# One-slot pauses between projection tiles, and a later value product for local-band slots, in an eight-core transformer block

**Trace summary.** How to read it: one execution, slowest core, us unless ns; L and a number is a source line. 1 busy time by engine, 2 the same in 40 slices (tenths; PEclk the granted TensorE clock), 3 DMA queues, 4 the chain that set the end, 5 groups by cost and what they waited for, 6 DMA issues and landing times.

```text
span 2675.4 us, 43330 instructions; the slowest of 8 cores (2663.7 to 2675.4 us)
## 1 busy us (share of the span) xinstructions
PE 2408.0 (90%) x17616; PEld 1329.6 (50%) x17616; DVE 603.8 (23%) x1344; ACT 518.9 (19%) x864; POOL 138.8 (5%) x261
## 2 busy tenths in 40 slices
PE   0267999999999999987999999999999999999999
PEld 0235666666666666653444444444444444444444
DVE  4433333333333333321541011011011010000000
ACT  1321333333333333332430000000000000000000
POOL 0020000000000000010000000000000000000000
PEclk8567999999999999988999999999999999999999
DMA  9676333334443334297333444443444437655530
GB/s 231 173 125 128 68 72 68 72 69 87 87 86 72 72 68 73 45 167 175 115 68 75 79 79 79 77 89 73 77 79 79 79 73 129 129 118 118 111 78 32
DMA packets 62447, 252.57 MB, mean 94 GB/s; under 512 B 7984, under 2 KB 8496, under 8 KB 47920
## 3 DMA queue, kind: packets, MB, share of 16 engines
q0 software_dynamic: 37008, 184.76, 38.8%
q1 hardware_dynamic: 25248, 65.03, 8.1%
HBM read 405.15 MB, written 16.78 MB: 158 GB/s over the span
## 4 chain that ended last, share of the span: by engine, by line
PE 81%; DMA 7%; DVE 6%; issue 3%; ACT 3%; DVEq 0%; SPq 0%; ACTq 0%; POOL 0%; POOLq 0%
PE PS L825 32%; PE PS L841 17%; PE PS L545 10%; PE PS L559 8%; PE PS L803 3%; DMA ARENA<-xtok 3%; PE PS L718 2%; PE PS L726 2%; PE PS L755 2%; DMA ARENA<-wmod 2%; DMA ARENA<-xoT 2%; DVE ARENA L1087 1%; PE PS L618 1%; ACT ARENA L869 1%; ACT ARENA L919 1%
## 5 line engine op out<-in xcount | busy, mean ns | idle before, releaser
L825 PE MATMUL PS<-ARENA 128*128 128x512 bf16 x4096 | 888.3, 380 | 9.1 <-ACT ARENA L935 9.1
L825 PEld LDWEIGHTS PS<-ARENA 128*128 128x128 bf16 x4096 | 401.5, 98 | 495.7 <-issue 15.2
L841 PE MATMUL PS<-ARENA 128*128 128x512 bf16 x2048 | 442.2, 379 | 0.0
L545 PE MATMUL PS<-ARENA 128*128 128x512 bf16 x1440 | 345.9, 380 | 23.1 <-ACT ARENA L887 23.1
L841 PEld LDWEIGHTS PS<-ARENA 128*128 128x128 bf16 x2048 | 200.4, 98 | 241.6
L919 ACT ACTIVATE ARENA<-PS 128x512 bf16<-128x512 f32 x352 | 210.0, 597 | 486.6 <-PE PS L726 319.4
L559 PE MATMUL PS<-ARENA 128*128 128x128 bf16 x4096 | 260.3, 220 | 12.6 <-DVE ARENA L1087 12.6
L1230 DVE TENSOR_TENSOR ARENA<-ARENA,PS 128x512 bf16<-128x512 bf16 x128 | 88.0, 688 | 779.8 <-ACT ARENA L969 779.8
L559 PEld LDWEIGHTS PS<-ARENA 128*128 128x128 bf16 x4096 | 238.2, 98 | 18.6 <-issue 14.8
L969 ACT ACTIVATE ARENA<-PS 128x512 bf16<-128x512 f32 x128 | 76.3, 597 | 788.5 <-PE PS L825 788.1
L545 PEld LDWEIGHTS PS<-ARENA 128*128 128x128 bf16 x1440 | 133.0, 98 | 152.1 <-issue 28.5
(11 more groups left out here) (106 smaller groups left out, 1269.6 us busy)
## 6 DMA issues: line engine op xcount, KB each, us to landing
ARENA<-wu POOLq DMA_DIRECT2D x64, 1024.0 KB, 7.8
ARENA<-wmod POOLq DMA_DIRECT2D x96, 512.0 KB, 11.6
ARENA<-wl POOLq DMA_DIRECT2D x32, 1024.0 KB, 10.0
ARENA<-wqkv POOLq DMA_DIRECT2D x48, 512.0 KB, 9.4
ARENA<-xtok SPq DMA_DIRECT2D x16, 1024.0 KB, 15.3
ARENA<-ARENA SPq DMA_DIRECT2D x96, 128.0 KB, 2.3
ARENA<-wo POOLq DMA_DIRECT2D x16, 512.0 KB, 27.6
ARENA<-xoT SPq DMA_DIRECT2D x32, 256.0 KB, 3.3
```

The lines of the kernel that those rows point to most:

```text
L545: mm = e.matmul(bank(F_BANK[t]), wqkv_sb[:, n % 2, part, dc, :], hT[:, dc, i * 512:(i + 1) * 512], start=(dc == 0), stop=(dc == NDC - 1))
L825: mm = e.matmul(bank(2 * (k % 4) + proj), wu_sb[:, hc % 3, proj, dc, :], h2[:, hf, dc, :], start=(dc == 0), stop=(dc == NDC - 1))
L841: mm = e.matmul(bank((2 * dc + hf) % 8), wl_sb[u % 8][:, hl, :], act_at(part * 32 + hl)[:, hf * 512:(hf + 1) * 512], start=(part == 0 and ...
```

**Old kernel.**

| | before |
|---|---|
| time, median of 3 runs | 2682.73 us (2679.2 to 2964.31) |
| profiled execution, time / span | 2676.91 us / 2675.4 us |
| TensorE busy | 2408.0 us, 90% of the span |
| VectorE / ScalarE busy | 603.8 us (23%) / 518.9 us (19%) |
| 600 to 700 us: TensorE, VectorE, ScalarE busy | 91.25, 33.95, 33.97 of 100 us, granted clock 1.00 |
| 800 to 900 us: TensorE, VectorE, ScalarE busy | 92.07, 37.03, 33.57 of 100 us, granted clock 1.00 |
| 2000 to 2675 us: TensorE busy | 671.54 of 675 us, granted clock 1.00 |
| chain that ended last, share of the span | PE 81%, DMA 7%, DVE 6%, issue 3%, ACT 3% |

**Computes.**

```python
h = _layernorm(x) * (1 + ca) + sa
# attention, 16 heads of 128; x is (4, 2048, 2048)
q, k, v = rope(h @ Wq), rope(h @ Wk), h @ Wv
o_cmp = softmax(mask(q @ mean64(k).T)) @ mean64(v)       # 32 blocks of 64 keys
blk_sel = top_k(p_cmp + 2 * current_block, 8)
o_slc = softmax(where(blk_sel & causal, q @ k.T, -inf)) @ v
o_swa = softmax(where(causal & (i - j <= 64), q @ k.T, -inf)) @ v
x = x + ga * ((o_cmp * g_cmp + o_slc * g_slc + o_swa * g_swa) @ Wo)
h = _layernorm(x) * (1 + cb) + sb
x = x + gb * ((gelu(h @ w_gating[0]) * (h @ w_gating[1])) @ w_linear)
```

**Change tried.** In a slot the hand-out of filler matmuls stops early where a Q, K or V tile has just ended and the next tile is of another kind (OT, the transposed attention output; SC, the block scores; T, the selection's transpose): the next tile starts in the next slot's filler. The cost target of each slot stays as it was, so the next slot takes what was left. The value product of a W slot comes three slots after its scores rather than two, so slots 2 and 9 have none, and slots 4 and 11 have two. The sums, the drains and the combine stay at their slots.

```diff
-LAG = 2
+PV_AT = {}
+for _p, _s in enumerate(SLOTS):
+    PV_AT.setdefault(_p + (3 if _s[0] == "W" else 2), []).append(_p)
+
+G_END = {g: p + 2 for p, g in LAST_OF_G.items()}
...
+BIG = ("Q", "K", "V")
 def _pace(h):
     tiles = _stage_tiles(h)
     costs = [COST[t[0]] for t in tiles for _ in range(N_MM[t[0]])]
-    ends = np.cumsum([N_MM[t[0]] for t in tiles])
+    ends = [int(x) for x in np.cumsum([N_MM[t[0]] for t in tiles])]
+    pauses = {ends[k] for k in range(len(tiles) - 1)
+              if tiles[k][0] in BIG and tiles[k + 1][0] not in BIG}
...
             acc += costs[i]
             i += 1
+            if i in pauses and p < NSL - 1:
+                break
...
                 scores(h, p)
-                gs = h * NSL + p - LAG
-                if gs >= 0:
-                    pv(gs // NSL, gs % NSL)
+                if h >= 1:
+                    for q in PV_AT.get(NSL + p, ()):
+                        pv(h - 1, q)
+                for q in PV_AT.get(p, ()):
+                    pv(h, q)
                 for _ in range(PACE[h][0][p]):
                     next(stream)
...
-        for gs in range(H * NSL - LAG, H * NSL):
-            pv(gs // NSL, gs % NSL)
+        for p in range(NSL, NSL + 2):
+            for q in PV_AT.get(p, ()):
+                pv(H - 1, q)
...
-                if p == LAG - 1 and h >= 1:
+                if p == G_END[1] - NSL and h >= 1:
                     cmp_out(h - 1, 1)
-                if p - LAG in LAST_OF_G and SLOTS[p - LAG][1] == 0:
+                if p == G_END[0]:
                     cmp_out(h, 0)
```

**Estimate beforehand.** TensorE was taken to bound the kernel while the heads run. From about 2680 us, 22 us (combine's waits) and 38 us (bank waits), together 60 us, less a few us taken off, left 2623 us, range 2610 to 2647.

**Effect.** Run time went down by 2.8%.

The changed kernel takes 2602.91 us (median of 4 runs, 2602.56 to 2605.33) against 2679.20 us before (median of 3 runs, 2675.66 to 2682.73): a ratio of 0.9715, 95% interval 0.9703 to 0.9728, or some 76 us less. The forecast was 2623 us with a range of 2610 to 2647, so the direction was right and the gain was underestimated. The profiled execution took 2602.71 us, its span is 2601.2 us (2675.4 us before, 74.2 us more).

The account below looks back on a forecast made before the run.

Parts of the forecast that it names:

- the price of a pause: In the heads, long tiles behind short ones wait 46.9 us for copied-out banks; pauses remove about four fifths, 38 us.
- the price of the combine's waits: First value products of a query group (L752) wait 22.4 us for VectorE's combine; nearly all should go, counted as 22 us.
- the full granted clock: While the heads run, TensorE is 91 to 92% busy at full granted clock.
- the deduction: A few us (3 us) off the gain, for losses at the output projection and residual loads or new small waits.
- The strongest way to the other side: In the heads, scores wait for exponentials queued behind ScalarE copies, 48 us over 16 heads, gain more than lost: about 2690 us.

**Why the gain was larger than predicted.**

**Main cause, and it was foreseen in kind.** While the heads run, TensorE is the engine that sets the pace (busy 91.25 of 100 us before, VectorE and ScalarE 34 each). In a head it stood still at six places that the change touches, twice for VectorE's combine of the query group before and four times for a bank that was not yet copied out. The change puts work that TensorE has to do anyway into these gaps. An undisturbed head fell from 59.63 to 54.97 us, and all of the gain lies between the first and the last head: 75.6 us in the mean of the eight cores (901.5 to 826.0 us), of spans that are 74.2 us shorter. With the pauses alone a head took 56.97 us, with the later value products alone 57.63: 2.66 and 2.00 us less, together the 4.66 us of the whole change, 69.9 us over 15 heads. The rest of the 75.6 us came from TensorE's granted clock, which the prediction had not counted.

**Right: the price of a pause.** The prediction read from the timeline that a pause puts one slot's scores and value product, 0.66 us, between the end of a long tile and the next use of its bank, and made that 38 us. It holds, with 39.9 us, and place by place. After the change the handover of the short tile of the transposed attention output (OT, L598) to the next K tile (L560) looks like this in TensorE's timeline (start us, us, instruction, count):

```profile
702.86 0.38 PE L560 MATMUL PS<-ARENA 128*128 128x512 bf16 x1
703.08 0.38 PE L733 MATMUL PS<-ARENA 128*128 128x384 bf16 x2
...
703.74 0.39 PE L598 MATMUL PS<-ARENA 128*128 128x128 bf16 x4
704.24 3.40 PE L560 MATMUL PS<-ARENA 128*128 128x512 bf16 x15
```

The long tile's last matmul starts at 702.86; scores and value product follow from 703.08 to 703.74, then the four matmuls of the short tile, and the next tile starts 0.50 us after these did, 0.22 us of which they need. 0.28 us are lost, where in the kernel before 0.99 us were (short tile at 742.97, next tile at 744.18, less 0.22). The same reading at all four places of a head gives 3.82 us lost before and 1.15 after, 2.67 us less; the pauses alone gave 2.66 us in each of 15 heads, 39.9 us. That the pause works by the time it covers, and not by a later start of the short tile, is shown from two sides: set behind the short tile instead of ahead of it, it gave the same (a head of 55.03 us), and lengthened to two slots it took the rest as well (a head of 53.85 us, 1.12 us less; 2593.71 us in all).

**Wrong: the price of the combine's waits.** The prediction took the idle time that the profile lists, 22.4 us for 30 waits, as what they cost, and counted 22 us. One of the 30, 2.48 us in the last head, hardly shrank (1.88 after); the others came to 19.9 us. By the length of a head it is 2.00 us, 30 us over 15 heads. The rows of the kernel before show where the rest is. One such wait in TensorE's timeline before (L729 is the last matmul of the scores, L752 the value product that waits, L545 the projection behind it):

```profile
735.99 0.38 PE L726 MATMUL PS<-ARENA 128*128 128x512 bf16 x1
736.20 0.22 PE L729 MATMUL PS<-ARENA 128*128 128x128 bf16 x1
737.07 0.53 PE L752 MATMUL PS<-ARENA 128*128 128x129 bf16 x4 [0.65 <-DVE ARENA L1113]
737.43 2.10 PE L545 MATMUL PS<-ARENA 128*128 128x512 bf16 x9
```

And the same instructions after (L744, L767, L560), where the value product stands in the next slot:

```profile
697.26 0.22 PE L744 MATMUL PS<-ARENA 128*128 128x128 bf16 x1
697.31 2.10 PE L560 MATMUL PS<-ARENA 128*128 128x512 bf16 x9
...
699.69 0.39 PE L767 MATMUL PS<-ARENA 128*128 128x129 bf16 x4
699.91 2.10 PE L560 MATMUL PS<-ARENA 128*128 128x512 bf16 x8
```

Undisturbed, the first takes 0.05 us to the next start and the value product 0.22, 0.27 together. Before, the two took from 736.20 to 737.43, 1.23 us. So this wait cost 0.96 us, not the 0.65 shown: the idle time is counted from the shown end of a matmul, 0.22 us after its start, when the next could have started 0.05 us after it, which hides 0.17 us; and the four matmuls behind the wait took 0.36 us rather than 0.22, which counts as busy, as the third of them waited again. The second such wait of a head, 0.70 us shown, cost 1.01 us by the same reading (756.18 to 757.46). Together 1.97 us a head, and 2.00 were measured. The Trainium skill, "Perfetto Trace Analysis", section "Tensor Engine Instruction (MATMUL, LD_WEIGHTS)", says that a matmul's end is computed by the profiler, from its size and a delay of the memory that it reads, and not observed. The trace fits this, as 512-column matmuls are shown 0.38 us long and start 0.216 us apart (nine in 1.94 us).

In the pauses' sum the same 0.17 us did no harm: it is lost at a short wait as at a long one, so it drops out of the difference.

**Wrong: the full granted clock.** The prediction took TensorE to run at full granted clock while the heads run, and so had no term for the clock. It had this from two stretches of 100 us on one core. Over all eight cores the clock fell to its lower level for a while in 36 of 112 heads of the kernel before, each time behind the modulation tile, that is after a wait of about 0.75 us for that tile's bank and its 64 matmuls of one column; such a head took 1.64 us more. That is 7.4 us a core in the mean. With the whole change no head of the 112 showed it, with the pauses alone none either, with the later value products alone 25, with a pause of two slots 2. So it is the pauses that took it away. The rows don't say which of the four pauses did, nor why the clock fell in one head and not in the next, which has the same work and the same waits.

**Wrong: the deduction.** The prediction took 3 us off for new waits and for gains that would not come through. Little of this showed: on the slowest core three heads of the changed kernel are 0.74 to 1.08 us longer than the others, for idle time that the profile puts under "issue". Behind the heads nothing was gained: from the last head's tile to the end it is 1522.8 us before and 1523.7 after in the mean of the eight cores (1526.0 and 1522.2 on the slowest).

**The strongest way to the other side** was that uneven slots let scores wait for exponentials, at about 2690 us. It did not come: within the heads no such wait shows in the rows, not even with the pauses made two slots long. One of 0.3 us stands near the end of the last head, before and after.

So the sum, in the spans' mean: 57 us were forecast as 22 + 38 - 3; 74.2 came as 30.0 (combine) + 39.9 (pauses) + 5.7 (the clock's 7.4, less 1.7 for heads that were longer for other reasons) - 1.4 (outside the heads). Of the 17.2 us between them 8.0 are the combine's waits, 5.7 the clock and the uneven heads, 3 the deduction and 1.9 the pauses, less the 1.4. The median of 2602.9 us fell below the range because two sizes were wrong in the same direction: the combine's waits were priced by idle time, and the clock was given no term.

**What to carry to other kernels.**

Price a short TensorE wait by starts: the time from the last start before it to the first undisturbed start behind it, less the spacing of the same instructions where nothing waits; here the idle column showed 0.65 us for a wait that cost 0.96. Where two PSUM banks alternate and a short tile sits between long ones, the copy of the long tile is not covered; other matmuls that must be done anyway belong in that gap, on either side of the short tile, as many as it takes until the bank is free. Read the granted clock in every repetition and on every core, not in a sample: here two stretches at 1.00 on one core hid that a third of the heads ran in part at the lower level, and where the waits for the banks were covered the clock stayed up as well, which the waits' own length does not price. The Trainium skill, "Perfetto Trace Analysis", section "Matmuls", advises to rotate independent groups through PSUM banks so that a copy overlaps the next group's matmuls; this trace adds that the group between must last until the bank is free. Here that was 1.2 us from the start of the short tile to the next one, twice the copy's own 0.60 us on ScalarE: the copy started 0.53 us after the start of the long tile's last matmul, and the next tile 0.25 us after the copy's end (last matmul 698.91, copy 699.44 to 700.04, next tile 700.29).

**What was not expected of the hardware.**

A row of several matmuls can hold a second wait. The four value matmuls right behind the combine's wait took 0.36 us to the next start against 0.22 undisturbed. The program has the first and the third of them wait, each for one step of the combine, and the timeline of the kernel before, read in narrow windows, shows these steps (L1113) and the matmuls (L752) apart:

```profile
736.58 0.34 DVE L1113 SCALAR_TENSOR_TENSOR ARENA<-PS,ARENA 128x128 bf16<-128x128 f32 x1
737.07 0.27 PE L752 MATMUL PS<-ARENA 128*128 128x129 bf16 x2 [0.65 <-DVE ARENA L1113]
...
737.32 0.27 PE L752 MATMUL PS<-ARENA 128*128 128x129 bf16 x2
```

The second step starts at 736.83, 0.25 us after the first, and the third matmul 0.25 us after the first: VectorE's pace, not a slow start of the engine. Behind the wait for a bank (744.18) six matmuls of 512 columns took 1.29 us to the next start, their undisturbed spacing.

In the kernel with pauses of two slots, two slots in a row without filler, each some 0.66 us of scores and value product, did not make TensorE wait for ScalarE, whose exponential takes 0.60 us.
